# Shared up products of six batches moved among the scores and sums of the last batch

**Profile.** How to read it: one execution, slowest core, us unless ns; L and a number is a source line. 1 busy time by engine, 2 the same in 40 slices (tenths; PEclk the granted TensorE clock), 3 DMA queues, 4 the chain that set the end, 5 groups by cost and what they waited for, 6 DMA issues and landing times.

```text
span 1147.7 us, 16391 instructions
## 1 busy us (share of the span) xinstructions
PE 1053.4 (92%) x6110; PEld 578.1 (50%) x6110; DVE 667.8 (58%) x1215; ACT 318.8 (28%) x446; POOL 579.1 (50%) x565
## 2 busy tenths in 40 slices
PE   6987989999999999999999997888999999999587
PEld 5975544454554454554545532247555555554232
DVE  2332363668778878687787785644334434443366
ACT  2421013223224133322232242320233333333121
POOL 1000005534877777787768778467444445545100
PEclk8998999999999999999999998698899999999799
DMA  4894049479473490581501306523899999984798
GB/s 159 301 382 163 1 142 405 172 270 386 171 271 128 148 327 22 196 300 39 208 29 44 123 20 239 186 108 131 303 366 330 372 359 345 369 309 165 300 420 339
DMA packets 93051, 259.60 MB, mean 226 GB/s; under 512 B 13727, under 2 KB 14111, under 8 KB 92208
## 3 DMA queue, kind: packets, MB, share of 16 engines
q1 hardware_dynamic: 40112, 145.26, 34.7%
q10 hardware_dynamic: 31872, 62.92, 14.5%
q0 software_dynamic: 20992, 50.42, 11.7%
HBM read 128.93 MB, written 138.00 MB: 233 GB/s over the span
## 4 chain that ended last, share of the span: by engine, by line
PE 81%; DMA 6%; DVE 6%; issue 2%; POOL 2%; ACT 2%; SPq 0%; POOLq 0%; ACTq 0%; DVEq 0%
PE banks L1215 18%; PE banks L1223 11%; PE banks L1726 10%; PE banks L1737 6%; PE banks L1712 6%; PE banks L1308 5%; PE banks L1378 5%; DMA e_eo<-y_d 4%; PE banks L1396 4%; PE banks L1237 3%; PE banks L1335 2%; PE banks L1209 1%; DVE t_nmx L1005 1%; PE banks L399 1%; PE banks L393 1%
## 5 line engine op out<-in xcount | busy, mean ns | idle before, releaser
L1596 POOL DMA_INDIRECT y_d<-e_eo,e_ids x128 | 124.4, 972 | 130.3 <-DVE e_eo L1665 98.4
L704 POOL TENSOR_TENSOR t_psum<-t_psum,t_probs 128x512 f32<-128x512 f32 x112 | 140.9, 1289 | 33.2 <-ACT t_probs L807 32.0
L1005 DVE TENSOR_REDUCE t_nmx<-banks 128x4 f32<-128x2048 f32 x56 | 128.1, 2288 | 41.5 <-PE banks L1308 41.5
L807 ACT ACTIVATE t_probs<-banks 128x2048 f32<-128x2048 f32 x56 | 105.1, 1878 | 148.2 <-PE banks L1381 148.2
L716 POOL DMA_INDIRECT xs_d<-r_norm,r_xaddr x96 | 95.6, 995 | 42.4 <-issue 26.6
L747 POOL DMA_INDIRECT ids_d<-r_tokk,r_addr x84 | 82.5, 982 | 49.1 <-DVEq L1158 26.9
L676 POOL TENSOR_TENSOR f_rstd<-f_veps,mhalf 128x2 f32<-128x2 f32 x24 | 16.9, 705 | 147.2 <-DVE f_veps L906 147.2
L1308 PE MATMUL banks<-b_key,b_qry 32*128 32x512 f32 x448 | 64.8, 648 | 13.1 <-DVE t_nmx L1005 11.3
L1712 PE MATMUL banks<-ident,e_xg 128*128 128x128 f32 x512 | 72.4, 286 | 4.0 <-DMA e_xg<-xs_d 3.9
L704 POOL TENSOR_TENSOR t_psum<-t_probs,t_probs 128x512 f32<-128x512 f32 x56 | 71.9, 1320 | 7.0 <-ACT t_probs L807 6.5
L1378 PE MATMUL banks<-b_qry,b_key 32*128 32x512 f32 x448 | 63.9, 640 | 8.4 <-ACT t_probs L807 8.4
(11 more groups left out here) (225 smaller groups left out, 1767.5 us busy)
## 6 DMA issues: line engine op xcount, KB each, us to landing
xs_d<-zero ACTq DMA_DIRECT2D x32, 1024.0 KB, 8.2
e_xg<-xs_d SPq DMA_DIRECT2D x32, 1024.0 KB, 9.9
y_d<-zero ACTq DMA_DIRECT2D x24, 1024.0 KB
e_xg<-y_d SPq DMA_DIRECT2D x16, 768.0 KB, 14.4
e_eo<-y_d SPq DMA_DIRECT2D x16, 768.0 KB, 14.7
wo<-in_wud SPq DMA_DIRECT2D x8, 768.0 KB, 6.0
wupT<-in_wud SPq DMA_DIRECT2D x8, 768.0 KB, 6.3
wdnT<-in_wud SPq DMA_DIRECT2D x8, 768.0 KB, 7.1
```

The costliest lines, as they stand in the source:

```text
L704: ins = g_.tensor_tensor(psum0[:, q, :], first[:, q, :], probs[s % NP][:, q, :], ALU.add)
L807: A(probs[s % NP][:, :, :], quad[:, :, :], ACT.Exp, scale=SCALE1).then_inc(W["exp_ok"], 1)
L1005: V.tensor_reduce(nmx[g][:, m, :], quad[:, :, :], axis=AX.X, op=ALU.max, negate=True).then_inc(W["mx_ok"], 1)
L1596: g_.indirect_dma_start(out=y_d, out_offset=bass.IndirectOffsetOnAxis(ap=ids[:, HC * p + n:HC * p + n + 1], axis=0), in_=eo[u][:, n, :], i ...
```

**Timings so far.**

- median of three runs: 1151.85 us
- profiled execution: 1149.67 us, span 1147.7 us
- TensorE (PE) busy: 1053.4 us (92%)
- VectorE (DVE) busy: 667.8 us (58%)
- ScalarE (ACT) busy: 318.8 us (28%)
- GpSimd (POOL) busy: 579.1 us (50%)
- share of TensorE in the chain that ended last: 81%

**Reference program.**

```python
x = x + tanh(g_xattn[1]) * attention(layernorm(x), ctx, ctx)   # 8 heads: scores, softmax, weighted sums
n = layernorm(x)                                               # 2048 rows of 512
su = n @ w_shared_up                                           # 512 -> 256: the shared up product
y_s, g_s = split(su, 2)
shared = silu(g_s) * y_s @ w_shared_down
scores = sigmoid(n @ w_gate)                                   # 64 experts, top 6, 256 slots each
routed = sum over the 6 of weight * expert(n)                  # silu(g_r) * v_r @ w_down, experts of width 64
x = x + tanh(g_ffn[1]) * (shared + routed)
```

**Patch.** L.up0 to L.up4 now stand among the last batch's scores and first exponentials, L.up5 and L.up6 among its last sums, L.up7 after L.pos1. Each product goes to one of the three work banks, and ScalarE copies it raw to SBUF, over the rows that it was made of; silu and the multiplication read that copy, after all stages. The rows of batches 0 to 5 are loaded by a new stage, L.load, after the last batch's feed-forward (F.down1/7); those of batch 6 are loaded at the end of the list as before.

```diff
-R.slots/5 R.places/5 T.Q4/6 T.sum0b/6 T.sum0c/6 F.down0/7 T.Q5/6 F.down1/7 T.V2/6 R.send0/5 T.Q6/6 F.stats3/7 F.norm3/7 T.A0/6
-T.Z0/6 T.V3/6
-T.sum1a/6 T.Q7/6 T.V4/6 T.sum1b/6 L.S0a/7 L.S0b/7 T.V5/6 T.cT/7 L.S1a/7 L.S1b/7 T.sum1c/6 L.S2a/7 L.S2b/7 T.A1/6 T.add0/6 R.send1/5 T.V6/6
-T.V7/6 T.Z1/6 L.S3a/7 L.S3b/7 L.P0/7 T.add1/6 R.acc/6 R.x0/5 R.stats/6 L.S4a/7 L.S4b/7 R.x1/5 L.M0/7 R.norm/6 L.Q0a/7 L.Q0b/7 R.turnA/6
-R.turnB/6 R.keep/6 R.x2/5 L.Q1a/7 L.Q1b/7 R.gates/6 R.send2/5 R.send3/5 L.S5a/7 L.S5b/7 R.x3/5 L.V0/7 L.V1/7 L.S6a/7 L.S6b/7 R.sigmoid/6
...
-L.Q4b/7 L.Q5a/7 L.Q5b/7 L.V2/7 L.Q6a/7 L.Q6b/7 L.A0/7 L.V3/7 L.Q7a/7 L.Q7b/7 L.V4/7 L.V5/7 L.A1/7 L.add0/7 L.V6/7 L.V7/7 L.up0/7 L.up1/7
-L.add1/7 L.stats0/7 L.stats1/7 R.send0/6 R.send1/6 R.send2/6 R.send3/6 L.norm0/7 L.norm1/7 L.turn0/7 L.turn1/7 L.gates0/7 L.gates1/7
-L.sigmoid0/7 L.sigmoid1/7 L.hot0/7 L.hot1/7 L.pos0/7 L.pos1/7 L.up2/7 L.up3/7 L.up4/7 L.up5/7 L.up6/7 L.up7/7 L.slots0/7 L.slots1/7
+R.slots/5 R.places/5 T.Q4/6 T.sum0b/6 T.sum0c/6 F.down0/7 T.Q5/6 F.down1/7 L.load/7 T.V2/6 R.send0/5 T.Q6/6 F.stats3/7 F.norm3/7 T.A0/6
+T.Z0/6 T.V3/6 T.sum1a/6 T.Q7/6 T.V4/6 T.sum1b/6 L.S0a/7 L.S0b/7 T.V5/6 T.cT/7 L.S1a/7 L.S1b/7 T.sum1c/6 L.S2a/7 L.S2b/7 L.up0/7 T.A1/6
+T.add0/6 R.send1/5 T.V6/6 T.V7/6 T.Z1/6 L.S3a/7 L.S3b/7 L.up1/7 L.P0/7 T.add1/6 R.acc/6 R.x0/5 R.stats/6 L.S4a/7 L.S4b/7 L.up2/7 R.x1/5
+L.M0/7 R.norm/6 L.Q0a/7 L.Q0b/7 R.turnA/6 R.turnB/6 R.keep/6 R.x2/5 L.Q1a/7 L.Q1b/7 R.gates/6 L.up3/7 R.send2/5 R.send3/5 L.S5a/7 L.S5b/7
+L.up4/7 R.x3/5 L.V0/7 L.V1/7 L.S6a/7 L.S6b/7 R.sigmoid/6 L.S7a/7 L.S7b/7 L.P1/7 R.hot/6 L.Q2a/7 L.Q2b/7 L.M1/7 L.Q3a/7 L.Q3b/7 R.pos/6
...
+L.V5/7 L.up5/7 L.A1/7 L.add0/7 L.V6/7 L.V7/7 L.up6/7 L.add1/7 L.stats0/7 L.stats1/7 R.send0/6 R.send1/6 R.send2/6 R.send3/6 L.norm0/7
+L.norm1/7 L.turn0/7 L.turn1/7 L.gates0/7 L.gates1/7 L.sigmoid0/7 L.sigmoid1/7 L.hot0/7 L.hot1/7 L.pos0/7 L.pos1/7 L.up7/7 L.slots0/7
...
-}
+} | {f"L.up{c}": ("raw_ok", 0, c + 1) for c in range(NB)}
...
+    raw = [t[:, 0:2, :].rearrange("p k s -> p (k s)") for t in nrT + [normRT]]
...
+        def shared_rows(b):
+            for n in ("x1_ok", "x1_mm", "up_mm", "ex_mm", "dn_mm"):
+                sp.wait_ge(W[n], 2 * NB)
+            sp.wait_ge(W["nr_kept"], 16 * (LB - 1))
+            for c in range(LB - 1):
+                sp.dma_start(nrT[c][:, :, :], nrT_d[c, :, :].rearrange("p (k s) -> p k s", k=KC)).then_inc(W["nr_in"], 16)
...
         sp.wait_ge(W["nr_kept"], 16 * LB)
-        for b in range(LB):
-            sp.dma_start(nrT[b][:, :, :], nrT_d[b, :, :].rearrange("p (k s) -> p k s", k=KC)).then_inc(W["nr_in"], 16)
+        sp.dma_start(nrT[LB - 1][:, :, :], nrT_d[LB - 1, :, :].rearrange("p (k s) -> p k s", k=KC)).then_inc(W["nr_last"], 16)
...
+        def shared_raw(c):
+            def stage(b):
+                act.wait_ge(W["su_mm"], c + 1)
+                A(raw[c], bank(f"L.up{c}", b)[:, :], ACT.Copy).then_inc(W["raw_ok"], 1)
+            return stage
...
         for b in range(NB):
-            act.wait_ge(W["su_mm"], b + 1)
-            A(shT[:, b, :], quad[:, b % G, S:2 * S], ACT.Silu).then_inc(W["es_ok"], 1)
+            act.wait_ge(W["raw_ok"], b + 1)
+            A(shT[:, b, :], raw[b][:, S:2 * S], ACT.Silu).then_inc(W["es_ok"], 1)
...
                 if c == 0:
-                    pe.wait_ge(W["nr_in"], 16 * LB)
-                    pe.wait_ge(W["exp_ok"], 8 * b + 16)
+                    pe.wait_ge(W["nr_in"], 16 * (LB - 1))
+                if c == LB - 1:
+                    pe.wait_ge(W["nr_last"], 16)
                 if c == LB:
                     pe.wait_ge(W["x4T_ok"], 2 * b + 2)
-                since(pe, W["shT_ok"], c - G + 1)
-                by_features(quad[:, c % G, :], wsu, normRT if c == LB else nrT[c], 0).then_inc(W["su_mm"], 1)
+                by_features(open_bank(f"L.up{c}", b), wsu, normRT if c == LB else nrT[c], 0).then_inc(W["su_mm"], 1)
...
-        pe.wait_ge(W["shT_ok"], NB)
+        pe.wait_ge(W["raw_ok"], NB)
...
+            if i == 0:
+                pe.wait_ge(W["shT_ok"], NB)
```

More of the change, by code:

```diff
@@ L452 @@
 F.best/7 T.S6/6 F.upA/7 R.sigmoid/5 T.S7/6 T.P1/6 F.upB/7 R.hot/5 T.Q2/6 F.weight/7 T.M1/6 F.expert0/7 F.keys/7 T.Q3/6 F.expert1/7 R.pos/5
-R.slots/5 R.places/5 T.Q4/6 T.sum0b/6 T.sum0c/6 F.down0/7 T.Q5/6 F.down1/7 T.V2/6 R.send0/5 T.Q6/6 F.stats3/7 F.norm3/7 T.A0/6 T.Z0/6 T.V3/6
-T.sum1a/6 T.Q7/6 T.V4/6 T.sum1b/6 L.S0a/7 L.S0b/7 T.V5/6 T.cT/7 L.S1a/7 L.S1b/7 T.sum1c/6 L.S2a/7 L.S2b/7 T.A1/6 T.add0/6 R.send1/5 T.V6/6
-T.V7/6 T.Z1/6 L.S3a/7 L.S3b/7 L.P0/7 T.add1/6 R.acc/6 R.x0/5 R.stats/6 L.S4a/7 L.S4b/7 R.x1/5 L.M0/7 R.norm/6 L.Q0a/7 L.Q0b/7 R.turnA/6
@@ L456 @@
-R.turnB/6 R.keep/6 R.x2/5 L.Q1a/7 L.Q1b/7 R.gates/6 R.send2/5 R.send3/5 L.S5a/7 L.S5b/7 R.x3/5 L.V0/7 L.V1/7 L.S6a/7 L.S6b/7 R.sigmoid/6
-L.S7a/7 L.S7b/7 L.P1/7 R.hot/6 L.Q2a/7 L.Q2b/7 L.M1/7 L.Q3a/7 L.Q3b/7 R.pos/6 R.slots/6 R.places/6 R.x0/6 R.x1/6 R.x2/6 R.x3/6 L.Q4a/7
-L.Q4b/7 L.Q5a/7 L.Q5b/7 L.V2/7 L.Q6a/7 L.Q6b/7 L.A0/7 L.V3/7 L.Q7a/7 L.Q7b/7 L.V4/7 L.V5/7 L.A1/7 L.add0/7 L.V6/7 L.V7/7 L.up0/7 L.up1/7
-L.add1/7 L.stats0/7 L.stats1/7 R.send0/6 R.send1/6 R.send2/6 R.send3/6 L.norm0/7 L.norm1/7 L.turn0/7 L.turn1/7 L.gates0/7 L.gates1/7
@@ L460 @@
-L.sigmoid0/7 L.sigmoid1/7 L.hot0/7 L.hot1/7 L.pos0/7 L.pos1/7 L.up2/7 L.up3/7 L.up4/7 L.up5/7 L.up6/7 L.up7/7 L.slots0/7 L.slots1/7
-L.places0/7 L.places1/7 L.rows0/7 L.rows1/7
+R.slots/5 R.places/5 T.Q4/6 T.sum0b/6 T.sum0c/6 F.down0/7 T.Q5/6 F.down1/7 L.load/7 T.V2/6 R.send0/5 T.Q6/6 F.stats3/7 F.norm3/7 T.A0/6
+T.Z0/6 T.V3/6 T.sum1a/6 T.Q7/6 T.V4/6 T.sum1b/6 L.S0a/7 L.S0b/7 T.V5/6 T.cT/7 L.S1a/7 L.S1b/7 T.sum1c/6 L.S2a/7 L.S2b/7 L.up0/7 T.A1/6
+T.add0/6 R.send1/5 T.V6/6 T.V7/6 T.Z1/6 L.S3a/7 L.S3b/7 L.up1/7 L.P0/7 T.add1/6 R.acc/6 R.x0/5 R.stats/6 L.S4a/7 L.S4b/7 L.up2/7 R.x1/5
@@ new lines @@
+L.M0/7 R.norm/6 L.Q0a/7 L.Q0b/7 R.turnA/6 R.turnB/6 R.keep/6 R.x2/5 L.Q1a/7 L.Q1b/7 R.gates/6 L.up3/7 R.send2/5 R.send3/5 L.S5a/7 L.S5b/7
+L.up4/7 R.x3/5 L.V0/7 L.V1/7 L.S6a/7 L.S6b/7 R.sigmoid/6 L.S7a/7 L.S7b/7 L.P1/7 R.hot/6 L.Q2a/7 L.Q2b/7 L.M1/7 L.Q3a/7 L.Q3b/7 R.pos/6
+R.slots/6 R.places/6 R.x0/6 R.x1/6 R.x2/6 R.x3/6 L.Q4a/7 L.Q4b/7 L.Q5a/7 L.Q5b/7 L.V2/7 L.Q6a/7 L.Q6b/7 L.A0/7 L.V3/7 L.Q7a/7 L.Q7b/7 L.V4/7
+L.V5/7 L.up5/7 L.A1/7 L.add0/7 L.V6/7 L.V7/7 L.up6/7 L.add1/7 L.stats0/7 L.stats1/7 R.send0/6 R.send1/6 R.send2/6 R.send3/6 L.norm0/7
@@ L462 @@
+L.norm1/7 L.turn0/7 L.turn1/7 L.gates0/7 L.gates1/7 L.sigmoid0/7 L.sigmoid1/7 L.hot0/7 L.hot1/7 L.pos0/7 L.pos1/7 L.up7/7 L.slots0/7
+L.slots1/7 L.places0/7 L.places1/7 L.rows0/7 L.rows1/7
 """.split()]
@@ L616, in main_loop @@
             "r_var", "r_rstd_ok", "x4n_ok", "m_ok", "pos_ok", "route_ok", "ids_ok", "shT_ok",
-            "yT_ok", "x2T_ok", "uT_ok", "egap_ok", "mrow_ok", "exp_ok", "kept_ok", "x4T_ok", "eg_ok", "es_ok",
+            "yT_ok", "x2T_ok", "uT_ok", "egap_ok", "mrow_ok", "exp_ok", "kept_ok", "x4T_ok", "eg_ok", "raw_ok", "es_ok",
             "zero_ok",
-            "nr_kept", "nr_in", "x_in", "xnT_in", "val_in", "cT_in", "key_in0", "key_in1", "accst0", "accst1", "xscat0", "xscat1", "scat0", "scat1", "xs_zero", "y_zero"):
+            "nr_kept", "nr_in", "nr_last", "x_in", "xnT_in", "val_in", "cT_in", "key_in0", "key_in1", "accst0", "accst1", "xscat0", "xscat1", "scat0", "scat1", "xs_zero", "y_zero"):
         W[name] = sem("b_" + name)
@@ L660, in r_keep @@
             sp.dma_start(nrT_d[b, :, :].rearrange("p (k s) -> p k s", k=KC), normRT[:, :, :]).then_inc(W["nr_kept"], 16)
-        steps({"F.keys": f_keys, "T.cT": t_values, "F.next": f_next, "R.acc": r_acc, "R.keep": r_keep})
+        def shared_rows(b):
[4 more added lines that the diff above has]
+                sp.dma_start(nrT[c][:, :, :], nrT_d[c, :, :].rearrange("p (k s) -> p k s", k=KC)).then_inc(W["nr_in"], 16)
+        steps({"F.keys": f_keys, "T.cT": t_values, "F.next": f_next, "R.acc": r_acc, "R.keep": r_keep, "L.load": shared_rows})
         sp.wait_ge(W["nr_kept"], 16 * LB)
-        for b in range(LB):
-            sp.dma_start(nrT[b][:, :, :], nrT_d[b, :, :].rearrange("p (k s) -> p k s", k=KC)).then_inc(W["nr_in"], 16)
+        sp.dma_start(nrT[LB - 1][:, :, :], nrT_d[LB - 1, :, :].rearrange("p (k s) -> p k s", k=KC)).then_inc(W["nr_last"], 16)
         r_acc(LB)
@@ L880, in scalar @@
             stages[name] = clearing(stages[name], lambda b: b < 2)
+        def shared_raw(c):
[3 more added lines that the diff above has]
+            return stage
+        for c in range(NB):
+            stages[f"L.up{c}"] = shared_raw(c)
         steps(stages)
@@ L1185, in vector @@
             dve.wait_ge(W["es_ok"], b + 1)
-            V.scalar_tensor_tensor(out=shT[:, b, :], in0=quad[:, b % G, 0:S], scalar=tg_f[:, 1:2], in1=shT[:, b, :],
+            V.scalar_tensor_tensor(out=shT[:, b, :], in0=raw[b][:, 0:S], scalar=tg_f[:, 1:2], in1=shT[:, b, :],
                                    op0=ALU.mult, op1=ALU.mult).then_inc(W["shT_ok"], 1)
@@ L1544, in load_acc @@
             if n == 0:
```

(2 more changed lines are left out.)

**Outcome.** New time over old: 1.0096, so slower.

The changed kernel takes 1162.69 us (median of 10 runs, 1159.59 to 1165.86) against 1151.52 us for the kernel before (10 runs, 1149.88 to 1154.8). The ratio is 1.0096, 95% interval 1.0079 to 1.0113: 11.1 us slower, 9.1 to 13.0. So two traces set side by side show 4 to 5 us more than the change costs.

What follows compares the result with a forecast made beforehand. It took the last batch's path through the turn to the experts' rows as the bound: 18 us of added products less 11.2 us of waits, about 7, less 3.5 from the clock, 3.5 us later: 1155.5 us, range 1145.5 to 1161.5.

Steps and rivals of the forecast that it cites:

- The path: Last batch's scores, maxima, exponentials and sums, then layer norm, routing, scatter and row loading for the experts, claimed to bound the kernel.
- the sum: At the last batch's turn: about 7 us of work left over less 3.5 us from the clock, 3.5 us later.
- all 11.2 us of TensorE's waits: Ahead of the turn: waits of 4.8 + 4.1 + 2.3 us, counted as filled by the moved products.
- Taking products away behind the last position product: After the last position product: gives nothing, since TensorE still idles 3.91 us for the experts' rows.
- The moved loading: Six batches' rows load earlier, where transfers are few; claimed to cost nothing.
- Step 1: Ahead of the turn: products fill 11.2 us of waits, and a higher clock gives back 3 to 4 us.
- 3.5 us from a higher clock: From 720 to 740 us, granted clock 0.71: full clock saves 4 to 5 us, 3 to 4 counted as given back.
- two waits of up to 2.4 us: Waits for the maxima from 720 to 740 us, said to have no product beside them.
- Step 2: Ahead of the turn: seven products instead of two, five more at 3.6 us each, 18 us of TensorE work.
- Step 3: TensorE's long idle stretch before the experts may leave their first transposes slow for a microsecond more.

**Why the prediction failed in size, though not in direction.**

It forecast a slower kernel, 1155.5 us, 1145.5 to 1161.5; measured were 1162.69 us, 11.1 us more than before by the ratio, where 3.5 us had been forecast. The path was right, the sum was not: the largest miss is that it let the products fill all 11.2 us of TensorE's waits, of which they filled 5.6.

**The cause.** TensorE works off its list in order. Three of the seven products now ahead of the last batch's turn (its transposes, from which the routing starts) stand where TensorE has no wait: behind the router's product of batch 6, behind the sixth pair of scores, and before the last two weighted sums. Each delays the routing, the scatter of the rows and the experts by nearly its 3.65 us. With these three and one product between the last sums and the turn, and the other four behind the last position product (the last small matmul that counts the rows of each expert), the kernel took 1161.2 us; with three products behind the third, fourth and fifth pair of scores in their stead 1150.5 us. With all products at their old places, but copies, banks and early loading as changed, it took 1151.7 us (ratio 0.9999). The Trainium skill, in "PSUM — Partial Sum Buffer", section "Engine vs sequencer instructions", says that matmuls "start and complete in program order"; these traces agree, the turn's transposes never passing a product.

**What was right.** Taking products away behind the last position product gives nothing: TensorE's wait for the experts' rows grew from 3.9 to 21.6 us. The moved loading costs nothing. The path runs through the turn.

**Step 1, all waits counted as filled.** The prediction let the products fill 11.2 us of waits and added 3.5 us from a higher clock, 14.7 us. It was measured in the run with five products among the scores and first exponentials and the other three behind the last position product. The first three, 11.0 us of work, moved the router's product of batch 6 by 0.9 us, so waits and clock together gave 10.1 us: 5.6 us of waits filled, net of the new ones, and 4.5 us from the clock. The next two products moved what follows by 6.9 of their 7.3 us. Over-credited: 14.7 - 10.1 - 0.4 = 4.2 us, the waits by 5.6 us too much, the clock by 1.4 us too little. Of the 11.2 us, 0.7 lie ahead of the first product, and the waits of 1.31 and 2.38 us before the last scores and the shifted scores stayed: they are for maxima of scores that come behind the products, and a wait can be filled only by a product that stands between it and the work that it hangs on. The wait for GpSimd's sum, 2.25 us, was filled by a product with weighted sums between the two, as it does not hang on them. The prediction saw that two waits of up to 2.4 us had no product beside them and still counted all 11.2 us. After them the clock fell to half as before: 0.50 from 740 to 760 us in the changed kernel.

**Step 2, seven products instead of two taken as five more.** The old two between the last sums and the turn took 7.17 us, but only 1.4 us of it lay on the path, the rest being hidden under 5.7 us of normalisation. The prediction itself said so and then set 7.2 us of old work against the new. Right is seven products, 25.6 us, less the one that is hidden there now (3.65) and less the 1.4, 20.5 us instead of 18: 2.5 us missed. The run with one product before the last two sums and one behind them bears this out roughly: 3.65 - 1.4 = 2.3 us by this count, 3.3 us measured by its ratio (1.7 to 5.0).

**Step 3, the clock at the turn.** In the profiled run of the change the turn and the gates took 2.17 and 3.52 us where they took 1.04 and 2.00 before, at a granted clock of 0.50, after a 2.0 us wait. About half of these 2.6 us lay on the path: from the start of the turn to the second position product it was 12.0 us, against 10.6 in the kernel before and 10.7 in the run with one product on either side of the last two sums, which had the same 2.0 us wait and then full clock. So the half clock cost 1.3 us. The prediction looked for such a loss only at the experts' first transposes, and spoke of 1 us there; they took 6.83 us against 6.97 before, no loss.

Together: 20.5 - 10.1 - 0.4 (what the fourth and fifth product gave back) + 1.3 = 11.3 us, against 11.1 measured (9.1 to 13.0). That it meets the measured value so closely is partly luck, since the terms come from single profiled runs and the clock falls at other moments in other runs. The gain of the first three products hangs on that most: the router's product took 2.00 us in the trace of the kernel before, but 3.68 us, still at half clock, in two other runs that had no product among the scores. The profiled run of the change has 2.7 us on top: the clock was 0.51 from 692 to 695 us, so that the third pair of scores took 3.21 us for 2.26 and the first product 5.51 for 3.72.

**What to carry to other kernels.**

Before work is moved ahead on the engine that bounds the kernel, list its waits there one by one, each with the work that it hangs on. A moved piece earns what it fills of a wait, and for that it must stand between the wait and that work. Here three products of 3.65 us filled 5.6 us of waits, and the clock, kept at full where it had been at half, gave 4.5 us more. At places with no wait and the clock at full before, two products cost 6.9 of their 7.3 us. Work behind which that engine waits for something else, here 3.9 us for the scattered rows, is already free: leave it. When old work is taken off such a place, credit only the part that was on the path.

**What the runs showed of the hardware.**

A wait can cost more than its length. With no product between the last sums and the turn TensorE was idle for 5.64 us, and the turn and the gates then took 5.7 us; with two products there, in the kernel before, 3.0 us. The 1.3 us won by an earlier start were gone in the clock: from the end of the last sums to the second position product it is 17.6 us in the kernel before and 17.7 us in the run with all products behind the last position product. With one product there it was 16.4 us in the run with one product on either side of the last two sums, where the clock stayed at full, and 17.7 us in the changed kernel, where the same 2.0 us wait was followed by half clock. The Trainium skill, in "Perfetto Trace Analysis", section "Matmul Optimizations", says that the matmul engine scales its power with its use and that matmuls should run back to back in batches; the traces agree at the turn for no wait (full clock) and for 5.64 us (half clock), and for 2.0 us they show both. They also show what its advice can cost: full clock from 704 to 736 us, granted 1.00 in the changed kernel, was bought with five products, 18 us of work, of which waits and clock gave back 10.5 us.

The clock is not the same in equal stretches of different runs. Until 692 us the list is the same in all kernels here, and TensorE has the same waits before the third pair of scores (1.15, 0.5 and 0.2 us). In five of the eight profiled runs the clock then fell to half for a few microseconds (the third pair of scores or the matmuls behind it took up to twice their time), in three it did not. Such falls, and that at the turn, may be part of the spread of equal kernels, 1159.6 to 1165.9 us for the changed one. What decides them was not tried.
